# Tile-shaped transfers and a new start order in a graph-network layer with residual and layer norm (one Trainium2 core)

## The chip, the cores and the metric

The kernel runs on one core of a Trainium2 chip. The metric is the device time of one execution in microseconds. Three executions of the kernel before gave a median of 345.32 us (345.2 to 345.74).

A core has five engines with a program each: TensorE (PE in the profile), VectorE (DVE), ScalarE (ACT), GpSimd (POOL) and SyncE (SP). They meet through semaphores alone. Transfers between HBM and on-chip memory are issued by SP and ACT here (SPq and ACTq in the profile; one more by POOL at the start) and are carried out by the core's 16 DMA engines.

## The reference

There are 16 independent graphs of 512 nodes with 256 features. For each graph, with `x` of 512 x 256 and `adj` of 512 x 512:

```python
Xw = X @ Wv + bv
sj = Xw @ aw[:d, 0]
si = Xw @ aw[d:, 0]
e = leaky_relu(sj[:, None, :] + si[:, :, None] + ab[0], negative_slope=0.2)
alpha_matrix = A * exp(e)
transition = alpha_matrix / (sum(alpha_matrix, axis=-1, keepdims=True) + 1e-12)
for k in range(3):
    H = H + Xk @ Wk[k] + bk[k]
    Xk = einsum('bij,bjd->bid', transition, Xk)
out = layernorm(x + relu(H))        # over the 256 features, no affine part
```

All data are float32. The kernel folds `aw` into `Wv`: two columns `Wv @ aw[:d]` and `Wv @ aw[d:]` stand beside the columns of `Wk[0]`, so that `sj` and `si` come out of the same product as `X @ Wk[0]`.

## The kernel before

**Tiles.** A graph's 512 nodes stand in NT = 4 tiles of 128 partitions. Row (q, t, c), with q in 0..3, t in 0..3 and c in 0..31, of `x` or `out` lies in partition 32q + c of tile t: tile t is made of four blocks of 32 consecutive rows, one in each quarter of the partitions. Every product is made of three products of float32 split in a high and a low part (`split_product`, L371, lines L380 to L382; `hop1`, L423; `hop2`, L440).

**Order.** No scheduler is at work: each engine's program is written out by hand, the first graphs apart, then a loop over the graphs that overlaps one graph's hops with the next one's features. TensorE goes through its program without a choice; what it waits for is written beside each product.

**The start.** SP issues all large loads in one queue (L333 to L342): x of the first graph in four transfers, one for each quarter of the partitions (`load_res`, L295, each 32 partitions x 4 tiles x 1 KB), then `Wv`, `Wk[0]`, `Wk[2]` and `Wk[1]`, the adjacency matrix in pieces of 512 B (`load_a`), x of the second graph, and x of the third in pieces of 256 B (`load_x`). ACT issues `aw` (as one row), `bv` and `ab`; POOL issues `bk`. TensorE multiplies zeros meanwhile (`warm_up`, L470, three groups of 6, 4 and 3 products of 512 columns). Between the first two groups it spreads `aw` over the partitions by a product of ones and the row (`spread_aw`, L458), which ACT copies to `aw_row` (L640). After the second group `turn_natural` (L403) transposes x of the first graph, four tiles for each of two halves of the features. `sum_bias` (L463) sums `bk` and spreads `bv`. After the third group come `features_b(FIRST)` (x times `Wk[0]` and the two folded columns), `spread_si` and `features_a(FIRST)`. VectorE makes the folded columns (L856) once `Wv` and `aw_row` are there, then the low parts of x (L701) and of the folded columns (L863), and takes the first features from PSUM (L706). ACT makes the high parts, POOL the low parts of the weights.

**The end.** For the last graph `finish_last` (L824) leaves the second hop tile by tile, measures mean and variance by `bn_stats` and `bn_aggr`, tiles 0 and 1 first, then 2 and 3 together. POOL makes the inverse deviations (L946 to L948), ACT normalises tiles 0 and 1, VectorE tiles 2 and 3 (L845). `store_last` (L272) stores two tiles at a time, SP for partitions 0 to 63 and ACT for 64 to 127, each in two transfers of 32 partitions x 2 tiles x 1 KB: eight transfers of 64 KB.

**Another transfer that the prediction speaks of.** From the fourth graph on, SP writes one column of the features to HBM (`write_si`, L318: 16 partitions with 32 floats each, to a destination of 4 x 4 x 32) and reads it back in all partitions (`read_si`, L325).

Of the kernel before, what the change touches and what calls it, by code (L numbers as in the profile page):

```python
# [10 lines left out]
P = 128  # L11
# [3 lines left out]
WARM_UPS = (6, 4, 3)  # L15
# [39 lines left out]
def gnn_resnorm(nc, x, adj, Wv, bv, aw, ab, Wk, bk, out):  # L55
# [21 lines left out]
    with ExitStack() as ctx:  # L77
# [26 lines left out]
        aw_sb = sb("aw_sb", [1, 2 * D])  # L104
# [58 lines left out]
        aw_spread = sem("aw_spread")  # L163
        aw_kept = sem("aw_kept")
# [12 lines left out]
        x_loaded = [sem(f"x_loaded{s}") for s in range(2)]  # L177
        res_loaded = [sem(f"res_loaded{s}") for s in range(2)]
# [55 lines left out]
        aw_ps = si_ps[:, :]  # L234
# [51 lines left out]
        def _(sp):  # L286
# [46 lines left out]
            load_res(FIRST)  # L333
# [32 lines left out]
            sp.wait_ge(stored[1], 16 * NQ * (B // 2 + 1))  # L366
# [3 lines left out]
        def _(pe):  # L370
            def split_product(ps, c0, c1, n, t):  # L371

                for dt in range(DT):
                    if t == 0:
                        pe.wait_ge(xt_split, DT * n.at + dt + 1)
                        if n == FIRST and c0 == WA:
                            pe.wait_ge(w0_split, dt + 1)
# [80 lines left out]
            def spread_aw():  # L458
                pe.wait_ge(bias_ones_made, 1)
                pe.wait_ge(aw_loaded, 16)  # L460
                pe.matmul(aw_ps, ones[0:1, :], aw_sb[:, :], start=True, stop=True).then_inc(aw_spread, 1)  # L461

            def sum_bias():  # L463

                pe.wait_ge(bk_loaded, 16)
# [46 lines left out]
            spread_aw()  # L512
            warm_up(WARM_UPS[1])
# [3 lines left out]
            warm_up(WARM_UPS[2])  # L517
# [4 lines left out]
            pe.wait_ge(wa_split, 1)  # L522
# [11 lines left out]
        def _(act):  # L534
# [100 lines left out]
            act.dma_start(aw_sb[:, :], aw.rearrange("e o -> o e")).then_inc(aw_loaded, 16)  # L635
            act.dma_start(bv_sb[:, :], bv.rearrange("(o e) -> o e", o=1)).then_inc(bv_loaded, 16)
            act.dma_start(ab_col[:, :], ab.partition_broadcast(P)).then_inc(ab_loaded, 16)
            act.preload_act_table(ACT.Exp)
            act.wait_ge(aw_spread, 1)
            act.copy(aw_row[:, :, :].rearrange("p m e -> p (m e)"), aw_ps).then_inc(aw_kept, 1)  # L640
# [5 lines left out]
            act.wait_ge(dots_made, 2 * DT)  # L646
            act.copy(w_high[:, :, WA + D:], w_raw[:, :, WA + D:]).then_inc(folded_high_made, 1)
            act.wait_ge(bias_summed, 1)
            act.copy(bv_row[:, :], bv_ps).then_inc(bv_kept, 1)
            act.copy(bias_row[:, 0:D], bias_ps).then_inc(bias_sum_kept, 1)  # L650
            act.wait_ge(wa_loaded, 2 * 16)
            act.copy(w_high[:, :, 0:WA], w_raw[:, :, 0:WA]).then_inc(wa_high_made, 1)
# [384 lines left out]
```

## Time and profile before

| | |
|---|---|
| median of three runs | 345.32 us |
| the profiled execution | 346.31 us |
| its span, first to last instruction | 344.5 us |
| PE busy | 335.0 us, 97% of the span |
| DVE, ACT, POOL busy | 274.4, 256.9, 245.2 us |
| moved by DMA | 45.83 MB, 133 GB/s over the span |

The profile is of one execution. Busy time is the time in which an engine has an instruction at work; the chain that ended last follows the work back from the last instruction and says which engine each step belongs to. The column of the granted TensorE clock shows full speed over nearly the whole span; at the start the distance between products of one size tells more.

### The profile page before, as it was taken

Reading aid. Unit: us, or ns where it says so; the run is one execution under the profiler, and the core shown is the slowest. Engines: PE = TensorE matmul, PEld = TensorE weight load, DVE = VectorE, ACT = ScalarE, POOL = GpSimd, SP = SyncE. Lnnn points to the kernel's source line nnn. Section 1 sums busy time; section 2 is a strip of 40 time slices with the busy share of each in tenths; the row PEclk is TensorE's granted clock in tenths of the full one; section 3 lists DMA queues with packets and bytes.
Section 4 is the critical chain, followed back from the end, with each engine's and each line's share of the span. In section 5 each row is a group of like instructions: output and inputs, shape, how many; then the busy total and the mean of one; then the engine's idle time right before and its main releaser. Section 6 shows DMA issues by size and latency. Waiting matters only on the chain.

```text
span 344.5 us, 6868 instructions
## 1 busy us (share of the span) xinstructions
PE 335.0 (97%) x2351; PEld 311.3 (90%) x2351; DVE 274.4 (80%) x689; ACT 256.9 (75%) x603; POOL 245.2 (71%) x280
## 2 busy tenths in 40 slices
PE   8999999999999999999999999999999999999992
PEld 4879899898999999898999989899998989999992
DVE  1588899597987979798897979889797967877675
ACT  2485948769697896969689696968969695979741
POOL 2426786967779596877959687786959775686822
PEclk9999999999999999999999999999999999999997
DMA  7999935897658488776848767684737573222204
GB/s 199 196 184 186 151 66 136 127 197 124 155 133 145 127 139 192 122 169 136 146 126 146 171 122 185 132 163 118 138 95 124 141 127 100 88 61 67 61 3 122
DMA packets 85162, 45.83 MB, mean 133 GB/s; under 512 B 33411, under 2 KB 83335, under 8 KB 85128
## 3 DMA queue, kind: packets, MB, share of 16 engines
q1 hardware_dynamic: 84628, 45.13, 64.5%
q8 instruction: 18, 0.29, 0.4%
q10 hardware_dynamic: 468, 0.27, 0.2%
q14 instruction: 16, 0.13, 0.2%
q0 software_dynamic: 32, 0.00, 0.0%
HBM read 36.97 MB, written 8.42 MB: 132 GB/s over the span
## 4 chain that ended last, share of the span: by engine, by line
PE 94%; DVE 4%; issue 1%; POOLq 0%; POOL 0%; DVEq 0%
PE feat_ps L380 13%; PE feat_ps L381 13%; PE feat_ps L382 13%; PE hop_ps L434 8%; PE hop_ps L436 8%; PE hop_ps L435 8%; PE hop_ps L451 8%; PE hop_ps L454 8%; PE hop_ps L450 8%; PE feat_ps L476 2%; PE hop_ps L409 1%; DVE h L758 1%; PE si_ps L461 1%; DVE at L695 1%; DVE y L768 1%
## 5 line engine op out<-in xcount | busy, mean ns | idle before, releaser
L929 POOL TENSOR_TENSOR alpha_low<-expo,alpha_high 128x512 fp32r<-128x512 f32 x64 | 85.4, 1358 | 8.6 <-DVE alpha_high L733 8.6
L380 PE MATMUL feat_ps<-w_high,xt_high 128*128 128x512 f32 (+1 forms) x256 | 87.5, 342 | 0.3 <-DVE xw L706 0.2
L381 PE MATMUL feat_ps<-w_low,xt_high 128*128 128x512 f32 (+1 forms) x256 | 87.3, 341 | 0.0
L382 PE MATMUL feat_ps<-w_high,xt_low 128*128 128x512 f32 (+1 forms) x256 | 87.3, 341 | 0.0
L434 PE MATMUL hop_ps<-g_high,alpha_high 128*128 128x258 f32 x256 | 72.7, 284 | 0.4 <-DVE g L745 0.4
L436 PE MATMUL hop_ps<-g_high,alpha_low 128*128 128x258 f32 x256 | 72.4, 283 | 0.0
L435 PE MATMUL hop_ps<-g_low,alpha_high 128*128 128x256 f32 x256 | 72.0, 281 | 0.0
L916 POOL TENSOR_TENSOR g_low<-g,g_high 128x256 fp32r<-128x256 f32 x60 | 51.6, 860 | 28.1 <-ACT g_high L581 28.0
L451 PE MATMUL hop_ps<-g_high,alpha_low 128*128 128x256 f32 x240 | 67.1, 279 | 0.0
L454 PE MATMUL hop_ps<-g_low,alpha_high 128*128 128x256 f32 x240 | 67.1, 279 | 0.0
L450 PE MATMUL hop_ps<-g_high,alpha_high 128*128 128x256 f32 x240 | 67.0, 279 | 0.0
L768 DVE SCALAR_TENSOR_TENSOR y<-h,x_res 128x256 f32<-128x256 f32 x64 | 59.9, 935 | 3.8
L586 ACT ACTIVATE squares<-y,total 128x256 f32<-128x256 f32 x60 | 30.6, 510 | 41.0 <-DVE y L768 39.8
L380 PEld LDWEIGHTS feat_ps<-w_high,xt_high 128*128 128x128 f32 x256 | 48.7, 190 | 6.0 <-issue 0.5
L382 PEld LDWEIGHTS feat_ps<-w_high,xt_low 128*128 128x128 f32 x256 | 48.9, 191 | 5.8
L381 PEld LDWEIGHTS feat_ps<-w_low,xt_high 128*128 128x128 f32 x256 | 48.8, 191 | 5.3
L720 DVE TENSOR_TENSOR g_low<-feat_ps,g_high 128x256 fp32r<-128x256 f32 x64 | 26.5, 417 | 31.9 <-ACT xw L551 30.2
L434 PEld LDWEIGHTS hop_ps<-g_high,alpha_high 128*128 128x128 f32 x256 | 48.4, 189 | 0.6 <-DVE g L745 0.6
L435 PEld LDWEIGHTS hop_ps<-g_low,alpha_high 128*128 128x128 f32 x256 | 48.6, 190 | 0.0
L436 PEld LDWEIGHTS hop_ps<-g_high,alpha_low 128*128 128x128 f32 x256 | 48.4, 189 | 0.0
L451 PEld LDWEIGHTS hop_ps<-g_high,alpha_low 128*128 128x128 f32 x240 | 45.1, 188 | 0.8
L450 PEld LDWEIGHTS hop_ps<-g_high,alpha_high 128*128 128x128 f32 x240 | 45.0, 188 | 0.7
(88 smaller groups left out, 682.6 us busy)
## 6 DMA issues: line engine op xcount, KB each, us to landing
a_blk<-in_adj_dram SPq DMA_DIRECT2D x64, 256.0 KB, 5.3
x_res<-in_x_dram SPq DMA_DIRECT2D x64, 128.0 KB, 2.7
out_dram<-y SPq DMA_DIRECT2D x60, 128.0 KB, 2.9
x_blk<-in_x_dram SPq DMA_DIRECT2D x56, 128.0 KB, 4.3
si_row<-si_nodes SPq DMA_DIRECT2D x13, 256.0 KB, 3.6
w_raw<-in_L_gnn_Wk_dram SPq DMA_DIRECT2D x3, 256.0 KB, 4.2
wv_sb<-in_L_gnn_Wv_dram SPq DMA_DIRECT2D x1, 256.0 KB, 3.7
out_dram<-y SPq DMA_DIRECT2D x4, 64.0 KB, 1.8
```

The source lines that it names most:

```text
L380: pe.matmul(ps, xh, w_high[:, dt, c0:c1], start=(dt == 0), stop=False)
L381: pe.matmul(ps, xh, w_low[:, dt, c0:c1], start=False, stop=False)
L382: mm = pe.matmul(ps, xl, w_high[:, dt, c0:c1], start=False, stop=(dt == DT - 1))
L434: pe.matmul(ps[:, 0:D + 2], ah, g2_high[:, j, :], start=(j == 0), stop=False)
L435: pe.matmul(ps[:, 0:D], ah, g2_low[:, j, :], start=False, stop=False)
L436: mm = pe.matmul(ps[:, 0:D + 2], al, g2_high[:, j, :], start=False, stop=(j == NT - 1))
L450: pe.matmul(ps, ah, g1_high[:, j, :], start=(j == 0), stop=False)
L451: pe.matmul(ps, al, g1_high[:, j, :], start=False, stop=False)
L454: mm = pe.matmul(ps, ah, g1_low[:, j, :], start=False, stop=(j == NT - 1))
L768: dve.scalar_tensor_tensor(out=y[:, b.slot, t, :], in0=h[:, t % 2, :], scalar=0.0, in1=x_res[:, b.slot, t, :], op0=ALU.max, op1=ALU.add, a ...
L916: pool.tensor_tensor(g1_low[:, t, :], g1[:, t, :], g1_high[:, t, :].bitcast(F32), ALU.subtract).then_inc(g1_split, 1)
L929: pool.tensor_tensor(alpha_low[:, n.slot, j, :], expo[:, j, :], alpha_high[:, n.slot, j, :].bitcast(F32), ALU.subtract).then_inc(alpha_spl ...
```

## The change

Six parts, all at the two ends of the program:

- `aw` is no longer spread by a product. SP loads it into all 128 partitions of `aw_row` by one transfer of 256 KB that repeats the row, behind x and ahead of `Wv`. `bk` is issued by ACT now, behind `bv`.
- x of the first graph comes in four transfers, one for each tile (`load_first`), with a semaphore each, and `turn_natural(FIRST)` transposes tile after tile, both halves of the features each.
- The warm-up products are 8 and 6, where there were 6, 4 and 3.
- VectorE makes the low part of the first half of x ahead of the folded columns, and that of the second half behind them. ACT copies the biases ahead of the folded columns. The high and low parts of `Wk[2]` and `Wk[1]` are made by halves.
- At the end tile 2 has its moments, inverse deviation and normalisation on its own, ahead of tile 3's.
- The last graph's output is stored by one transfer for each tile: SP stores tiles 0 and 3, ACT tiles 1 and 2.

```diff
-WARM_UPS = (6, 4, 3)
+WARM_UPS = (8, 6)
...
-        def store_last(engine, queue, tiles):
-
-            for q in range(queue * NQ // 2, (queue + 1) * NQ // 2):
-                engine.dma_start(out_d[LAST.at, q][:, tiles],
-                                 y[q * Q:(q + 1) * Q, LAST.slot, tiles]).then_inc(stored[LAST.slot], 16)
+        def store_last(engine, t):
+
+            engine.dma_start(out[LAST.at].rearrange("(q t c) d -> t q c d", t=NT, c=Q)[t],
+                             y[:, LAST.slot, t]).then_inc(stored[LAST.slot], 16)
...
+            def load_first():
+                for t in range(NT):
+                    sp.dma_start(x_res[:, FIRST.slot, t], x[FIRST.at].rearrange("(q t c) d -> t q c d", t=NT, c=Q)[t]).then_inc(first_x_loaded[t], 16)
...
-            load_res(FIRST)
+            load_first()
+            sp.dma_start(aw_row[:, :, :].rearrange("p m e -> p (m e)"),
+                         aw.rearrange("e o -> (o e)").partition_broadcast(P)).then_inc(aw_loaded, 16)
             sp.dma_start(wv_sb[:, :, :], wv_d).then_inc(wv_loaded, 16)
...
             sp.wait_ge(normalised, NT * LAST.at + EARLY)
-            store_last(sp, 0, slice(0, EARLY))
-            sp.wait_ge(last_normalised, NT - EARLY)
-            store_last(sp, 0, slice(EARLY, NT))
+            store_last(sp, 0)
+            sp.wait_ge(last_normalised, 2)
+            store_last(sp, 3)
...
-                pe.wait_ge(res_loaded[n.slot], 16 * NQ)
-                after(pe, xt_split, DT * n.at)
-                for dt in range(DT):
-                    for t in range(NT):
+                if n == SECOND:
+                    pe.wait_ge(res_loaded[n.slot], 16 * NQ)
+                    pe.wait_ge(xt_split, DT * n.at)
+                for t in range(NT):
+                    if n == FIRST:
+                        pe.wait_ge(first_x_loaded[t], 16)
+                    for dt in range(DT):
                         mm = pe.transpose(natural_bank(dt)[:, t * P:(t + 1) * P], x_res[:, n.slot, t, dt::DT],
                                           ident[:, :])
-                    mm.then_inc(natural_turned, 1)
+                        if t == NT - 1:
+                            mm.then_inc(natural_turned, 1)
...
             warm_up(WARM_UPS[0])
-            spread_aw()
-            warm_up(WARM_UPS[1])
             pe.wait_ge(ident_made, 1)
             turn_natural(FIRST)
             sum_bias()
-            warm_up(WARM_UPS[2])
+            warm_up(WARM_UPS[1])
...
-            store_last(act, 1, slice(0, EARLY))
-            act.wait_ge(last_normalised, NT - EARLY)
-            store_last(act, 1, slice(EARLY, NT))
+            store_last(act, 1)
+            act.wait_ge(last_normalised, 1)
+            store_last(act, 2)
...
                 measure(LAST, 2)
+                dve.wait_ge(stats_made, 3)
+                gather_moments(LAST, (2,))
                 leave_hop2(LAST, 3)
                 add_residual(LAST, 3)
                 measure(LAST, 3)
-                dve.wait_ge(stats_made, NT)
-                gather_moments(LAST, range(EARLY, NT))
-
-                dve.wait_ge(inv_std_made, LAST.at + 2)
+                dve.wait_ge(stats_made, 4)
+                gather_moments(LAST, (3,))
                 for t in range(EARLY, NT):
+                    dve.wait_ge(inv_std_made, LAST.at + t)
...
+            low_x(FIRST, 0)
             dve.wait_ge(wv_loaded, 16)
-            dve.wait_ge(aw_kept, 1)
+            dve.wait_ge(aw_loaded, 16)
...
-            low_x(FIRST, 0)
-            low_x(FIRST, 1)
             dve.wait_ge(folded_high_made, 1)
             dve.tensor_tensor(w_low[:, :, WA + D:], w_raw[:, :, WA + D:], w_high[:, :, WA + D:].bitcast(F32),
                               ALU.subtract).then_inc(folded_split, 1)
+            low_x(FIRST, 1)
```

On TensorE the program of before begins as follows (`feat_ps<-warm` is a warm-up product, `si_ps<-aw_sb` the spreading of `aw`, `hop_ps<-ident,x_res` a transpose of x, `hop_ps<-bk_rows` and `bv_sb` the biases):

```order
L476 MATMUL feat_ps<-warm 128x512 [waits warm_made]
L476 MATMUL feat_ps<-warm 128x512 x5
L461 MATMUL si_ps<-aw_sb,ones 128x512 [waits aw_loaded,bias_ones_made]
L476 MATMUL feat_ps<-warm 128x512 [waits warm_made]
L476 MATMUL feat_ps<-warm 128x512 x3
L409 MATMUL hop_ps<-ident,x_res 128x128 [waits res_loaded0,ident_made]
L409 MATMUL hop_ps<-ident,x_res 128x128 x7
L466 MATMUL hop_ps<-bk_rows,ones 128x256 [waits bk_loaded]
L468 MATMUL hop_ps<-bv_sb,ones 128x256 [waits bv_loaded]
L476 MATMUL feat_ps<-warm 128x512 [waits warm_made]
L476 MATMUL feat_ps<-warm 128x512 x2
L380 MATMUL feat_ps<-w_high,xt_high 128x258 [waits w0_split,xt_split,folded_split]
```

And after the change, with one wait ahead of each tile's two transposes:

```order
L478 MATMUL feat_ps<-warm 128x512 [waits warm_made]
L478 MATMUL feat_ps<-warm 128x512 x7
L414 MATMUL hop_ps<-ident,x_res 128x128 [waits first_x_loaded0,ident_made]
L414 MATMUL hop_ps<-ident,x_res 128x128
L414 MATMUL hop_ps<-ident,x_res 128x128 [waits first_x_loaded1]
L414 MATMUL hop_ps<-ident,x_res 128x128
L414 MATMUL hop_ps<-ident,x_res 128x128 [waits first_x_loaded2]
L414 MATMUL hop_ps<-ident,x_res 128x128
L414 MATMUL hop_ps<-ident,x_res 128x128 [waits first_x_loaded3]
L414 MATMUL hop_ps<-ident,x_res 128x128
L468 MATMUL hop_ps<-bk_rows,ones 128x256 [waits bk_loaded,bias_ones_made]
L470 MATMUL hop_ps<-bv_sb,ones 128x256 [waits bv_loaded]
```

The product with `aw` and the second group of warm-up products are gone from ahead of the transposes, and the one wait for x has become four.

On SP the program of before begins with these transfers (the shape is that of the destination, the innermost number in floats):

```order
L297 DMA x_res<-in_x_dram 32x4x256 x4
L334 DMA wv_sb<-in_L_gnn_Wv_dram 128x512
L335 DMA w_raw<-in_L_gnn_Wk_dram 128x2x256
L337 DMA w_raw<-in_L_gnn_Wk_dram 128x2x256 x2
L293 DMA a_blk<-in_adj_dram 32x16x128 x4
L297 DMA x_res<-in_x_dram 32x4x256 x4
L289 DMA x_blk<-in_x_dram 32x16x64 x4
```

After the change:

```order
L293 DMA x_res<-in_x_dram 128x1x256 x4
L334 DMA aw_row<-in_L_gnn_aw_dram 128x512
L336 DMA wv_sb<-in_L_gnn_Wv_dram 128x512
L337 DMA w_raw<-in_L_gnn_Wk_dram 128x2x256
L339 DMA w_raw<-in_L_gnn_Wk_dram 128x2x256 x2
L289 DMA a_blk<-in_adj_dram 32x16x128 x4
L297 DMA x_res<-in_x_dram 32x4x256 x4
L285 DMA x_blk<-in_x_dram 32x16x64 x4
```

The first four transfers have 128 partitions and one tile each instead of 32 partitions and four tiles (their source in HBM is 4 blocks of 32 rows), and a transfer of 256 KB has come in behind them.

At the end of SP's program the transfers change shape as follows (ACT's end changes alike):

```order
 L330 DMA out_dram<-y 32x4x256 [waits normalised]
 L330 DMA out_dram<-y 32x4x256 x3
-L275 DMA out_dram<-y 32x2x256 [waits normalised]
-L275 DMA out_dram<-y 32x2x256
-L275 DMA out_dram<-y 32x2x256 [waits last_normalised]
-L275 DMA out_dram<-y 32x2x256
+L271 DMA out_dram<-y 4x32x256 [waits normalised]
+L271 DMA out_dram<-y 4x32x256 [waits last_normalised]
```

Four transfers of 32 x 2 pieces of 1 KB have become two of 4 x 32 pieces of 1 KB.

## Rows read from the trace of the kernel before

**Rows 1.** The page, part 4: the chain that ended last, by engine.
```profile
PE 94%; DVE 4%; issue 1%; POOLq 0%; POOL 0%; DVEq 0%
```

**Rows 2.** The chain in order of time, 0 to 20 us: start us, us, what.
```profile
1.32 2.93 PE feat_ps L476 x6
4.25 2.00 PE si_ps L461 x2
6.25 2.00 PE feat_ps L476 x4
8.26 1.71 PE hop_ps L409 x8
9.96 1.15 PE hop_ps L466 x2
...
11.97 1.58 PE feat_ps L476 x3
13.54 0.21 PE feat_ps L380
...
17.21 0.12 PE feat_ps L381
```

**Rows 3.** The timeline, 0 to 26 us: start us, us, engine, line, what.
```profile
0.74 1.86 SPq L297 DMA_DIRECT2D x_res<-in_x_dram  x4
...
17.82 1.29 DVE L695 STREAM_TRANSPOSE at<-a_blk 128x512 f32<-128x512 f32 x2
```

**Rows 4.** The tile x_res, 0 to 3 us: time from issue to landing.
```profile
DMA to landing us min/median/max: 2.4/2.9/3.6
```

**Rows 5.** The page, part 3: SP's queue: packets, MB, share of 16 engines.
```profile
q1 hardware_dynamic: 84628, 45.13, 64.5%
```

**Rows 6.** DMA issues of the whole span: count, KB each, median us to landing.
```profile
a_blk<-in_adj_dram SPq DMA_DIRECT2D x64, 256.0 KB, 5.3
x_res<-in_x_dram SPq DMA_DIRECT2D x64, 128.0 KB, 2.7
out_dram<-y SPq DMA_DIRECT2D x60, 128.0 KB, 2.9
x_blk<-in_x_dram SPq DMA_DIRECT2D x56, 128.0 KB, 4.3
si_row<-si_nodes SPq DMA_DIRECT2D x13, 256.0 KB, 3.6
w_raw<-in_L_gnn_Wk_dram SPq DMA_DIRECT2D x3, 256.0 KB, 4.2
wv_sb<-in_L_gnn_Wv_dram SPq DMA_DIRECT2D x1, 256.0 KB, 3.7
out_dram<-y SPq DMA_DIRECT2D x4, 64.0 KB, 1.8
...
si_nodes<-si_block SPq DMA_DIRECT2D x13, 2.0 KB
```

**Rows 7.** DMA, 0 to 2.6 us: busy tenths in 40 slices; SP's queue.
```profile
DMA  0000000000000000000000000008696578767598
...
q1 hardware_dynamic: 204, 0.19, 24.4%
```

**Rows 8.** DMA, 340.4 to 344.5 us: busy tenths in 40 slices; SP's and ACT's queues.
```profile
DMA  0000000027879999897569989899840000000000
...
q1 hardware_dynamic: 320, 0.26, 27.4%
q10 hardware_dynamic: 320, 0.26, 19.1%
```

**Rows 9.** The timeline, 340 to 346 us.
```profile
340.46 1.86 SPq L275 DMA_DIRECT2D out_dram<-y  x4
...
340.75 0.74 DVE L845 TENSOR_SCALAR y<-y,moments,inv_std 128x256 f32<-128x256 f32 x2 [1.08 <-POOL inv_std L947]
```

More of the change, by code:

```diff
@@ L177, in gnn_resnorm @@
         x_loaded = [sem(f"x_loaded{s}") for s in range(2)]
+        first_x_loaded = [sem(f"first_x_loaded{t}") for t in range(NT)]
         res_loaded = [sem(f"res_loaded{s}") for s in range(2)]
@@ L361, in _ @@
             sp.wait_ge(normalised, NT * LAST.at + EARLY)
-            store_last(sp, 0, slice(0, EARLY))
-            sp.wait_ge(last_normalised, NT - EARLY)
-            store_last(sp, 0, slice(EARLY, NT))
+            store_last(sp, 0)
+            sp.wait_ge(last_normalised, 2)
+            store_last(sp, 3)
             sp.wait_ge(stored[0], 16 * NQ * (B // 2))
-            sp.wait_ge(stored[1], 16 * NQ * (B // 2 + 1))
+            sp.wait_ge(stored[1], 16 * NQ * (B // 2 - 1) + 16 * NT)
         @block.tensor
@@ L375, in split_product @@
                         pe.wait_ge(xt_split, DT * n.at + dt + 1)
-                        if n == FIRST and c0 == WA:
-                            pe.wait_ge(w0_split, dt + 1)
+                        if n == FIRST:
+                            pe.wait_ge(w0_split if c0 == WA else wa_split, dt + 1)
                     xh = xt_high[:, slot3(n), dt, t * P:(t + 1) * P]
@@ L456, in hop2, with sum_bias @@
                     mm.then_inc(hop2_done, 1)
-            def spread_aw():
+            def sum_bias():
                 pe.wait_ge(bias_ones_made, 1)
-                pe.wait_ge(aw_loaded, 16)
-                pe.matmul(aw_ps, ones[0:1, :], aw_sb[:, :], start=True, stop=True).then_inc(aw_spread, 1)
-            def sum_bias():
                 pe.wait_ge(bk_loaded, 16)
@@ L645, in _ @@
                 act.copy(w_high[:, dt, WA:WA + D], w_raw[:, dt, WA:WA + D]).then_inc(w0_high_made, 1)
-            act.wait_ge(dots_made, 2 * DT)
-            act.copy(w_high[:, :, WA + D:], w_raw[:, :, WA + D:]).then_inc(folded_high_made, 1)
             act.wait_ge(bias_summed, 1)
@@ L650, in _ @@
             act.copy(bias_row[:, 0:D], bias_ps).then_inc(bias_sum_kept, 1)
+            act.wait_ge(dots_made, 2 * DT)
+            act.copy(w_high[:, :, WA + D:], w_raw[:, :, WA + D:]).then_inc(folded_high_made, 1)
             act.wait_ge(wa_loaded, 2 * 16)
-            act.copy(w_high[:, :, 0:WA], w_raw[:, :, 0:WA]).then_inc(wa_high_made, 1)
+            for dt in range(DT):
+                act.copy(w_high[:, dt, 0:WA], w_raw[:, dt, 0:WA]).then_inc(wa_high_made, 1)
             leaky(FIRST, 0)
@@ L765, in add_residual @@
                     after(dve, stored[b.slot], 16 * NQ * b.pair)
-                    dve.wait_ge(res_loaded[b.slot], 16 * NQ * (b.pair + 1))
+                    after(dve, res_loaded[b.slot], 16 * NQ * (b.pair + b.slot))
                 dve.wait_ge(hop_out, hop2_left(b, t))
@@ L985, in iteration @@
                     mean_shift(b, slice(0, EARLY))
-                    inverse_std(b, 1, slice(EARLY, NT))
+                    inverse_std(b, 1, slice(2, 3))
+                    inverse_std(b, 2, slice(3, 4))
             pool.memset(warm[:, :].bitcast(F32), 0.0).then_inc(warm_made, 1)
-            pool.dma_start(bk_rows[:, :], bk).then_inc(bk_loaded, 16)
             pool.memset(ident[:, :], 0.0).then_inc(ident_zeroed, 1)
@@ L1004, in _ @@
                                    w_high[:, dt, WA:WA + D].bitcast(F32), ALU.subtract).then_inc(w0_split, 1)
-            pool.wait_ge(wa_high_made, 1)
-            pool.tensor_tensor(w_low[:, :, 0:WA], w_raw[:, :, 0:WA], w_high[:, :, 0:WA].bitcast(F32),
-                               ALU.subtract).then_inc(wa_split, 1)
+            for dt in range(DT):
+                pool.wait_ge(wa_high_made, dt + 1)
+                pool.tensor_tensor(w_low[:, dt, 0:WA], w_raw[:, dt, 0:WA], w_high[:, dt, 0:WA].bitcast(F32),
+                                   ALU.subtract).then_inc(wa_split, 1)
             for j in range(NT):
```

10 lines of the change are left out of this document (2 added, 8 removed).

## The prediction

> **What bounds the kernel now.** I read the chain of waits by engine first: 94% of it is TensorE [rows 1]. Nothing in the change touches the steady loop over the graphs, so a gain or a loss can only come from the start, before TensorE has real products, and from the end, after its last one. So I read the chain in order of time next [rows 2]. From 1.32 to 13.54 us TensorE goes through its preparations without waiting for anything: six warm-up products, the spreading of `aw`, four more, the eight transposes of x, the biases (9.96 to 11.97), three more; the first features start at 13.54. There the reader is to see the clock too: products of 258 columns follow each other at 0.21 us at 13.54 and at 0.12 us at 17.21. That is 1.2 GHz and about 2.15 columns per ns, so the lower of the clock's two levels and then the upper (2.4 GHz). Third, the end: the stores go out from 340.46 on, the last two tiles are normalised from 340.75 to 341.49 [rows 9], packets move from about 341.2 (slice 8 of 40, each 0.1025 us) to 343.5 [rows 8], and the span ends at 344.5. The last 2 us are transfers alone. Fourth, because both ends are to get transfers of a new shape, I read the packet counts.
>
> **How wide a transfer runs.** SP's queue moved 84628 packets [rows 5]. Its issues [rows 6] with the piece sizes that the kernel gives (512 B for `a_blk`, 256 B for `x_blk`, 1 KB for `x_res`, `out` and `w_raw`, 2 KB for `si_row` and `wv_sb`, 128 B for `si_nodes`) make 64 x 512 + 64 x 128 + 60 x 128 + 56 x 512 + 13 x 128 + 3 x 256 + 128 + 4 x 64 + 13 x 16 = 80336 pieces of data. 4292 packets are left over. The 265 transfers other than `si_nodes` take 16 each, 4240, if each closes with one packet on each of the 16 DMA engines. 52 are left for the 13 writes of `si_nodes`: 4 each. So I read that this write ran on 4 of the 16 engines, though it has 16 pieces. It is the only one on this queue whose side in HBM is opened by a dimension of 4 (4 x 4 x 32); all others are opened by 32 or more on both sides. The new transfers are of just this kind: 4 x 32 x 256 in HBM, 128 partitions on chip. I take it that they run on 4 engines each, and that these are the same four, because no row shows transfers of one queue on different sets.
>
> The Trainium skill (DMA: Bandwidth & Descriptors, section Why a DMA increments its semaphore by 16 and not by 1) says that a transfer runs on the largest number of engines, up to 16, that divides the outermost count of both sides, and on the lowest-numbered ones. The first half agrees with the 4 closing packets above; the second half no row here shows, and it speaks against the rival of different fours below.
>
> **The end.** All four stores together are 512 KB, 512 pieces of 1 KB. On four engines that is 128 on each. What one piece costs an engine: in the tail ACT's queue kept 16 engines busy for 19.1% of 4.1 us, 12.5 us for 256 pieces, 49 ns; SP's 27.4%, 18.0 us, 70 ns [rows 8]. (The 64 closing packets in each are left in.) The loads at the start are like the first: 24.4% of 2.6 us x 16 = 10.2 us for 204 packets, 50 ns [rows 7]. I take 49 ns, which two of the three rows give, and keep 70 as the upper end. 128 x 49 ns = 6.3 us from 341.2, so the last packet goes at 347.5 instead of 343.5: **+4.0 us**. At 70 ns it is 9.0 us and +6.7. The 1.0 us behind the last packet stays.
>
> The other edits at the end cost nothing: one more wait and one `bn_aggr` on VectorE ahead of tile 3, one more small group on POOL, four issues fewer. Tile 3 is normalised at about 341.5 as before, within some tenths, and the four engines are busy with the other three tiles until 341.2 + 96 x 0.049 = 345.9. That cover is over 3 us thick. If it is gone (wide transfers), those edits are worth the issue time of the last of SP's four stores, about 0.4 us (1.86 / 4, [rows 9]), as a gain.
>
> **The start.** Four steps on TensorE's path.
> - Warm-up: 6 products took 2.93 and 3 took 1.58 [rows 2], 0.45 each and 0.23 once. Eight take 3.8: until 5.15.
> - x: the four issues go out between 0.74 and 2.60 [rows 3], the first packet at 1.76 (slice 27 of 40, each 0.065 us, [rows 7]). Before, the last of the four landed about 3.6 us after its issue at 2.1, at 5.8 [rows 3, 4]. On four engines a tile is 32 pieces x 50 ns = 1.6 us: the last packets of the tiles go at 3.4, 5.0, 6.6 and 8.2. With 0.6 us for landing (an estimate: it has to lie within the 1.0 us behind the last packet at the end) the fourth tile is there at 8.8. TensorE waits for it, and its last two transposes (1.71 / 8 = 0.21 each) end at 9.2 instead of 9.96.
> - Biases 2.0 us as before: until 11.2. Six products 2.93: until 14.1. The first features start at 14.1 instead of 13.54. So the 2.0 us that the product with `aw` gives back, and the product groups that move, are eaten by the wait for x.
> - Features: 24 products. Before, they took 13.54 to 17.45, with the clock rising at about 15.8. If it rises there again, as TensorE is busy without a break from 11.2 on, 8 products at 0.215 and 16 at 0.12 end at 17.7. **+0.2 us.**
>
> VectorE is not later than that: the folded columns can begin when `Wv` has landed (behind x and `aw` on the four engines, 8.2 + 2 x 0.8 + 0.6, about 10.4) and need about 1.9 us; the low part of the second half of x then ends at about 14, and is wanted 0.65 us after the first features. The repeated row of `aw` is 256 KB more in the queue; `si_row` is of the same shape and lands in 3.6 us [rows 6]. The adjacency behind it is taken up by VectorE at 17.82 [rows 3]; in the four engines' queue it comes up to 2 us later than before, which that time just covers. Bounds for the start: -1.0 (the clock rises early, below) and +2.9 (x at 70 ns a piece lands at 11.3, 2.6 later).
>
> **The sum**, against the profiled execution: 346.31 + 4.0 + 0.2 = 350.5. That execution lies 1.0 above the median of the runs shown, 345.32, so I predict **349.5**. The likeliest case's own range is 347.5 to 352.
>
> **Rivals.**
> - *Wide transfers.* The new shapes spread over 16 engines as the old ones did. For: both sides have 128 rows, and 80336 pieces in 265 other transfers did so. Against: the 4 closing packets of `si_nodes`, whose 16 rows were not spread either. Then x is there at 5.8, transposes end at 6.9, biases at 8.9, six products at 11.8, the features end at 16.4 (1.0 earlier), the end gains 0.4: 343.9, faster. The same comes from a rule of the Trainium skill (DMA: Bandwidth & Descriptors, Anatomy of one DMA): a transfer costs about 2.0 us fixed and little for its bytes, so fewer and larger stores would be better. Here the 64 KB stores landed in 1.8 us [rows 6], which agrees with it, but all of them were wide.
> - *Different fours.* Each transfer takes four other engines. The fourth tile of x lands at 2.1 + 1.0 + 1.6 + 0.6 = 5.3 and the start gains 1.0; the last store ends at 341.5 + 1.0 + 1.6, 0.6 later than 343.5: 344.9, about even.
> - *An early clock.* Eight products without a break bring the upper level before the transposes and it holds until the features. For: nothing but those eight products; before, 6 did not do it. Against: TensorE now waits for x between 5.6 and 8.8. The features then wait for the low parts of x and the biases, and the gain stops at 1.0 us: 348.3.
> - *Slow pieces.* 70 ns at both ends: +6.7 and up to +2.6, about 353 to 354. For: SP's half of the stores ran so. Against: that half had all 16 engines on 32 partitions at a time.
>
> **Chances.** The forecast 0.60, early clock 0.14, slow pieces 0.11, wide 0.10, different fours 0.05. A measurement of this kernel tells about 0.2%, 0.7 us, from no change. Faster: 0.12 (wide, and part of different fours); the same: 0.03; slower: 0.85. The range 346.0 to 353.0 holds the forecast, the early clock and half of the slow pieces, 0.80.
>
> **What would show it.** In the profile after: the packets at the end last some 6 us instead of 2.3, at a quarter of the busy share, and SP waits for the stores until about 348; ACT's queue has 8 closing packets for its two stores, not 32. At the start the transposes come in four pairs with gaps, the last pair at about 9. If the pairs follow without a gap before 7 us, the width is wrong, and with it the sign. If the width is right but the tail is 9 us, the price of a piece was. If the first features start at 0.12 us, the clock step was.

## The result, and the profile after

The changed kernel takes 359.33 us (median of 4 runs, 358.64 to 360.08), the kernel before beside it on the same chip 345.53 (345.2 to 346.63). The ratio is 1.0394, interval 1.0362 to 1.0426: 13.8 us slower. The forecast was 349.5 with a range up to 353.0. The sign and the width, four DMA engines for each of the new transfers, were right; both terms of the sum were too small, the one of the start by far, because steps in it failed.

The page of the kernel after, parts 3 and 4: a queue's packets, MB and share of 16 engines; the chain that ended last, by engine.

```profile
q1 hardware_dynamic: 84668, 45.39, 62.2%
q10 hardware_dynamic: 416, 0.27, 0.3%
...
PE 84%; DVE 6%; DMA 3%; ACT 1%; issue 1%; SPq 1%; POOL 1%; POOLq 0%; DVEq 0%
```

TensorE has 84% of the chain instead of 94% [rows 1]; VectorE, transfers and ScalarE have come into it. The packets follow from the counting rule of the prediction: from 84628 [rows 5], the four loads of x close with 4 packets instead of 16 (-48), SP sends two stores that close with 4 instead of four that close with 16 (-56), and the row of `aw` brings 128 pieces and 16 closing packets (+144). That makes 84668, the number on the page.

The span of the profiled execution is 357.6 us instead of 344.5. Four marks, read from the timelines, cut it into stretches (the other columns are the experiments below):

| us from the start of the span | before | after | e1 | e2 | e3 | e4 | e5 | e6 | e7 | e8 | e9 | e10 |
|---|---|---|---|---|---|---|---|---|---|---|---|---|
| first features begin | 13.34 | 18.33 | 18.79 | 12.40 | 12.40 | 13.34 | 19.70 | 19.00 | 18.75 | 12.33 | 11.53 | 17.39 |
| scores are spread | 17.96 | 23.69 | 24.14 | 17.14 | 17.16 | 17.87 | 24.59 | 24.47 | 24.07 | 16.09 | 16.11 | 23.09 |
| second graph's adjacency: its first tile is turned (VectorE) | 31.97 | 39.23 | 38.16 | 31.18 | 31.22 | 31.90 | 38.63 | 38.51 | 39.61 | 30.13 | 30.14 | 37.13 |
| last tile normalised | 341.49 | 348.86 | 347.79 | 340.76 | 340.82 | 341.40 | 348.18 | 348.12 | 349.21 | 339.72 | 339.75 | 346.63 |
| span ends | 344.5 | 357.6 | 350.9 | 349.3 | 343.9 | 349.3 | 351.1 | 352.6 | 362.9 | 342.6 | 342.6 | 349.5 |

Between the third and the fourth mark nothing moves by more than 0.15 us in any column. The loss is 7.3 us ahead of the steady loop (31.97 to 39.23) and 5.7 us behind the last normalised tile (3.0 to 8.7 us). The prediction had 0.2 and 4.0. The changed kernel, e1, e6 and e7 have the same program up to the last stores; in these four executions the steady loop begins at 38.16 to 39.61, so the loss at the start is 6.2 to 7.6 us.

**The start.** The timeline of the kernel after, from 3 to 24 us: start us, us, engine, line, what [idle before <- what ended it].

```profile
5.18 0.47 PE L414 MATMUL hop_ps<-ident,x_res 128*128 128x128 f32 x2 [0.32 <-DMA x_res<-in_x_dram]
8.36 0.70 PE L414 MATMUL hop_ps<-ident,x_res 128*128 128x128 f32 x2 [2.71 <-DMA x_res<-in_x_dram]
10.40 0.70 PE L414 MATMUL hop_ps<-ident,x_res 128*128 128x128 f32 x2 [1.34 <-DMA x_res<-in_x_dram]
12.65 0.70 PE L414 MATMUL hop_ps<-ident,x_res 128*128 128x128 f32 x2 [1.55 <-DMA x_res<-in_x_dram]
...
18.33 0.39 PE L382 MATMUL feat_ps<-w_high,xt_high 128*128 128x258 f32 x1
18.78 2.72 POOL L1006 TENSOR_TENSOR w_low<-w_raw,w_high 128x512 fp32r<-128x512 f32 x2 [0.52 <-ACT w_high L650]
18.80 1.55 DVE L867 CUSTOM_DVE_ANT_0 scratch<-bv_row,aw_row 128x256 f32<-128x256 f32 x1
20.39 1.39 DVE L867 CUSTOM_DVE_ANT_0 scratch<-bv_row,aw_row 128x256 f32<-128x256 f32 x1
22.21 1.42 DVE L704 TENSOR_TENSOR xw<-feat_ps,bias_row 128x258 f32<-128x258 f32 x4
23.69 0.65 PE L425 MATMUL si_ps<-ident,xw 128*128 128x128 f32 x4 [1.96 <-DVE xw L704]
```

The transposes, one block of eight at 8.26 before [rows 2], now stand in four pairs, each behind a wait for its tile of x; the tiles come 3.2, 2.0 and 2.2 us apart. Below them two products of VectorE with the bias take 1.55 and 1.39 us while GpSimd makes the low parts of the other weights, and TensorE then waits 1.96 us for `xw`.

The chain of the kernel after in order of time, 0 to 30 us: start us, us, what.

```profile
3.88 11.49 DMA wv_sb<-in_L_gnn_Wv_dram
...
15.39 0.42 DVE scratch L856
...
18.28 0.60 DVE xt_low L699
...
18.88 1.47 DVE scratch L867
...
24.57 0.23 PE feat_ps L383
...
25.04 0.39 PE feat_ps L382
25.43 0.43 PE feat_ps L383
...
28.42 0.26 PE feat_ps L384
```

`Wv` is under way for 11.49 us (3.7 before, [rows 6]) and VectorE cannot begin the folded columns until 15.39. The last four rows show the clock: products of 512 columns go from 0.23 us, the upper of the two levels (2.4 GHz), to 0.43, the lower (1.2 GHz), behind TensorE's 1.96 us of idleness, and back at 28.42.

DMA of the kernel after, 0 to 13 us: busy tenths in 40 slices of 0.325 us; issues, with KB and us to landing.

```profile
DMA  0000000102222614665968999999999999999999
...
w_raw<-in_L_gnn_Wk_dram SPq DMA_DIRECT2D x3, 256.0 KB, 11.3
...
aw_row<-in_L_gnn_aw_dram SPq DMA_DIRECT2D x1, 256.0 KB, 11.1
wv_sb<-in_L_gnn_Wv_dram SPq DMA_DIRECT2D x1, 256.0 KB, 11.5
```

From 2.9 to 4.2 us, while x comes with little beside it, the sixteen engines together are two tenths busy, where the same load before reached five to nine [rows 7]. The row of `aw` and the weights behind it in the queue land 11 us after their issue.

**The end.** DMA of the kernel after, 348 to 358 us, 40 slices of 0.25 us; the two queues' packets, MB, share of 16 engines.

```profile
DMA  0000121222222222223221302222222221000000
GB/s 0 0 0 0 29 25 41 70 57 86 78 94 98 94 98 90 98 90 86 29 20 20 25 16 53 74 94 82 86 90 98 98 86 61 29 0 0 0 0 0
...
q10 hardware_dynamic: 264, 0.26, 10.0%
q1 hardware_dynamic: 264, 0.26, 9.0%
```

There are 528 packets, 512 pieces and 4 closing packets for each of the four stores, where the tail before had 640 [rows 8]. They run from 349.0 to 356.7, 7.7 us instead of 2.3, and never above 98 GB/s. In the middle, from 352.75 to 354.0, the rate falls to 16 to 29. The engines are not idle there: of the 43 packets between 352.6 and 354.1, ACT's 15 take 280 ns each (17.5% of 16 engines x 1.5 us) and SP's 28 take 61. Over the whole tail a packet takes 58 ns ((10.0% + 9.0%) of 16 x 10 us, for 528).

### The profile page after: what moved, and what is told of

Its sections match the earlier page's. It is cut to its first block, busy times and chain, and to the rows that moved or that the text cites. A ratio compares the mean times of both kernels' runs of the same rounds, so it can differ in the third digit from the quotient of the medians.

```text
span 357.6 us, 6865 instructions
## 1 busy us (share of the span) xinstructions
PE 334.8 (94%) x2350; PEld 310.8 (87%) x2350; DVE 277.0 (77%) x689; ACT 256.5 (72%) x603; POOL 245.7 (69%) x282
## 3 DMA queue, kind: packets, MB, share of 16 engines
q1 hardware_dynamic: 84668, 45.39, 62.2%
## 4 chain that ended last, share of the span: by engine, by line
PE 84%; DVE 6%; DMA 3%; ACT 1%; issue 1%; SPq 1%; POOL 1%; POOLq 0%; DVEq 0%
PE feat_ps L382 12%; PE feat_ps L383 12%; PE feat_ps L384 12%; PE hop_ps L440 8%; PE hop_ps L457 8%; PE hop_ps L460 8%; PE hop_ps L442 8%; PE hop_ps L456 8%; PE hop_ps L441 8%; DMA wv_sb<-in_L_gnn_Wv_dram 3%; DVE scratch L867 1%; SPq L293 1%; DVE scratch L856 1%; DVE xw L704 1%; DVE expo L726 1%
## 5 line engine op out<-in xcount | busy, mean ns | idle before, releaser
L766 DVE SCALAR_TENSOR_TENSOR y<-h,x_res 128x256 f32<-128x256 f32 x64 | 58.6, 915 | 3.7
## 6 DMA issues: line engine op xcount, KB each, us to landing
wv_sb<-in_L_gnn_Wv_dram SPq DMA_DIRECT2D x1, 256.0 KB, 11.5
```

Source lines behind the costliest of these rows:

```text
L766: dve.scalar_tensor_tensor(out=y[:, b.slot, t, :], in0=h[:, t % 2, :], scalar=0.0, in1=x_res[:, b.slot, t, :], op0=ALU.max, op1=ALU.add, a ...
```

## The experiments

The theory is the prediction's own: the shape of a transfer's list sets its engines, and all of the loss comes from that. The rivals are that the order of the work at either end costs it, the row of `aw` by the queue, or the third tile's own normalisation.

**e1, e2, e3: the width given back, in the changed kernel.** e1 stores the last graph as before, two tiles at a time by quarters of 32 partitions; e2 loads x by quarters with one wait; e3 has both.

```diff
# e1
-            engine.dma_start(out[LAST.at].rearrange("(q t c) d -> t q c d", t=NT, c=Q)[t],
-                             y[:, LAST.slot, t]).then_inc(stored[LAST.slot], 16)
+            for q in range(queue * NQ // 2, (queue + 1) * NQ // 2):
+                engine.dma_start(out_d[LAST.at, q][:, tiles],
+                                 y[q * Q:(q + 1) * Q, LAST.slot, tiles]).then_inc(stored[LAST.slot], 16)
# e2
-                for t in range(NT):
-                    sp.dma_start(x_res[:, FIRST.slot, t], x[FIRST.at].rearrange("(q t c) d -> t q c d", t=NT, c=Q)[t]).then_inc(first_x_loaded[t], 16)
+                for q in range(NQ):
+                    sp.dma_start(x_res[q * Q:(q + 1) * Q, FIRST.slot], res_d[FIRST.at, q]).then_inc(first_x_loaded[0], 16)
```

> The changed kernel (359.3 us) with only the last stores given back their old shape, eight transfers of 32 partitions x 2 tiles. Width theory (the new stores run on 4 of 16 DMA engines): the time from the first store's issue to the end falls from 9.6 us to about 4.0, so 359.3 - 5.6 = 353.7 us; the start stays as it is. Rival (the end is longer because of fewer, larger transfers or of tile 2's own normalisation, not of the width): 358 to 359.5 us.

> The changed kernel with only x of the first graph given back its old shape, four transfers of 32 partitions x 4 tiles, all waited for at once; aw's repeated row stays in the queue behind them. Width theory: x lands at about 6 us instead of 12.6, Wv at about 8 instead of 15.4, the first features start at about 12 instead of 18.3, and the steady loop begins 7 us earlier: about 352 us. Rival (the start is late because of aw's 256 KB in the queue and the new order on VectorE and POOL): 357 us or more.

> Both shapes given back; what is left of the change is aw by the queue, 8 + 6 warm-up products, the new order of the splits and tile 2 normalised on its own. Width theory: the two gains add, 359.3 - 7.2 - 5.6 = 346.5, and less if the missing product with aw pays: 344 to 346.5 us. Rival: 355 us or more.

Measured: e1 352.72 us, ratio to before 1.0209 (1.0158 to 1.026). e2 350.53, 1.0147 (1.0096 to 1.0197). e3 345.63, 1.000 (0.9969 to 1.0032). With the width given back at one end that end's loss is gone and the other's stays: the table has a tail of 3.1 us in e1 and 8.5 in e2, and the steady loop at 38.16 and 31.18. e1 and e2 lie 1.0 and some 1.5 us below what was expected; in e1 the start was 1.1 us shorter than in the changed kernel's profiled execution, for a reason that the clock gives (below). With both, the order, the row of `aw`, the warm products and the third tile's own normalisation cost nothing together that these runs can tell. They also gain almost nothing, though e3's transposes stand 2.3 us earlier than before. Of that, 1.3 us go to six warm products ahead of the features where there were three (2.93 and 1.65 us); where more of it went is the matter of e8.

**e4, e5: the narrow transfers alone, in the kernel before.** e4 stores the last graph's tiles one by one, with the waits of the changed kernel, e5 loads x by tiles and still waits for all of them at once; nothing else is changed.

```diff
# e4
-            for q in range(queue * NQ // 2, (queue + 1) * NQ // 2):
-                engine.dma_start(out_d[LAST.at, q][:, tiles],
-                                 y[q * Q:(q + 1) * Q, LAST.slot, tiles]).then_inc(stored[LAST.slot], 16)
+            engine.dma_start(out[LAST.at].rearrange("(q t c) d -> t q c d", t=NT, c=Q)[t],
+                             y[:, LAST.slot, t]).then_inc(stored[LAST.slot], 16)
# e5
-            load_res(FIRST)
+            for t in range(NT):
+                sp.dma_start(x_res[:, FIRST.slot, t], x[FIRST.at].rearrange("(q t c) d -> t q c d", t=NT, c=Q)[t]).then_inc(res_loaded[FIRST.slot], 16)
```

> The kernel before (345.5 us) with only its last stores by tile, four transfers of 128 partitions (4 x 32 x 256 in HBM). Width theory: 345.5 + 5.6 = 351 us. Rival (it is tile 2's own normalisation or the order at the end): 345 to 346 us.

> The kernel before with one edit: the first graph's x comes in four transfers of a tile, still waited for all at once; attention row, order and stores as before. Width theory: the tiles' pieces share four DMA engines and Wv waits behind them there, so Wv lands at 13 to 15 us instead of about 7, the spread of the first scores moves from 17.96 to 22 to 24 us, and the time is 350 to 352 us (4.5 to 6.5 above before; somewhat less than the 7.3 us that the changed kernel lost at its start, since the attention row's repeated pieces are not in the queue). Rival (the attention row by the queue or the new order made the loss at the start): 346 us or less.

Measured: e4 350.98 us, 1.015 (1.0099 to 1.0202), where 351 was expected; that is 4.8 us above the kernel before beside it, and its tail is 7.9 us against the changed kernel's 8.7. e5 352.56, 1.0198 (1.0152 to 1.0243), 0.6 above the range that was given: the shape of the load alone costs 6.8 us. The timeline of e5:

```profile
14.38 1.95 PE L410 MATMUL hop_ps<-ident,x_res 128*128 128x128 f32 x8 [6.12 <-DMA x_res<-in_x_dram]
...
15.36 0.43 DVE L857 CUSTOM_DVE_ANT_0 scratch<-wv_sb,aw_row 128x256 f32<-128x256 f32 x1 [14.35 <-DMA wv_sb<-in_L_gnn_Wv_dram]
...
24.59 0.65 PE L420 MATMUL si_ps<-ident,xw 128*128 128x128 f32 x4 [0.52 <-DVE xw L707]
```

TensorE waits for x until 14.38 and VectorE for `Wv` until 15.36. The row of `aw` is not in this queue, and x still comes later than in the changed kernel (12.65), so that row is not what slows x.

**e6, e7: other widths for the changed kernel's stores.** e6 stores each tile by four transfers of 32 rows, e7 by two of 64 rows; order and waits stay.

```diff
# e6
-            engine.dma_start(out[LAST.at].rearrange("(q t c) d -> t q c d", t=NT, c=Q)[t],
-                             y[:, LAST.slot, t]).then_inc(stored[LAST.slot], 16)
+            for q in range(NQ):
+                engine.dma_start(out_d[LAST.at, q][:, t],
+                                 y[q * Q:(q + 1) * Q, LAST.slot, t]).then_inc(stored[LAST.slot], 16)
# e7
+            for half in range(2):
+                engine.dma_start(out[LAST.at].rearrange("(q t c) d -> t q c d", t=NT, c=Q)[t][2 * half:2 * half + 2],
+                                 y[64 * half:64 * half + 64, LAST.slot, t]).then_inc(stored[LAST.slot], 16)
```

> The changed kernel with one edit: each tile of the last graph is stored by four transfers of 32 rows (16 transfers in all), in the same order and after the same waits. Width theory: all 16 engines work, the end after the last normalised tile is again about 4 us, and the time is 352 to 353.5 us, that of the run with the old store shape (352.7). Rival (a store for every tile costs by itself, or the last tiles' normalisation does): 357 to 360 us.

> The changed kernel with one edit: each tile of the last graph is stored by two transfers of 64 rows, a list that opens with 2 instead of 4. If the number that opens the list sets the number of engines, and the engines are the lowest ones for every transfer, two engines carry all 512 pieces, 256 each: at 50 to 60 ns a piece 12.8 to 15.4 us instead of 7.6, and the time is 364 to 367.5 us. Rival a (the two halves go to different engines, or the pieces alone decide): about 359.4 us, no change. Rival b (engines are given out by rows): below 356 us.

Measured: e6 354.26 us, 1.0257 (1.0201 to 1.0313); e7 363.40, 1.0519 (1.0471 to 1.0568). DMA of e7, 348 to 363 us, 40 slices of 0.375 us:

```profile
DMA  0000111101111111111111111111111111111000
GB/s 0 0 0 3 14 25 30 38 30 49 33 44 38 41 46 41 30 44 25 49 49 49 46 46 49 49 49 46 49 46 49 49 46 49 49 46 36 14 0 0
DMA packets 528, 0.52 MB, mean 35 GB/s; under 512 B 16, under 2 KB 528, under 8 KB 528
...
q1 hardware_dynamic: 264, 0.26, 5.5%
q10 hardware_dynamic: 264, 0.26, 5.5%
```

e7 has twice as many stores as the changed kernel and the same 16 closing packets (528 in all), two for each of the eight, so each runs on two engines. 5.5% of 16 x 15 us is 13.2 us for each queue's 264 packets, 50 ns a packet; 528 of them on two engines make 13.2 us, and the packets run from 349.1 to 362.2. Were the two halves of a tile on different pairs, it would be 6.6. The list's opening number sets the count, and it is the same engines each time: the rival "different fours" falls by this. The median lies 0.6 us below the expected range, the profiled execution (364.74) inside it.

The Trainium skill (DMA: Bandwidth & Descriptors, section Why a DMA increments its semaphore by 16 and not by 1) has the rule: the largest number up to 16 that divides the outermost count of both sides, on the lowest-numbered engines. The first half agrees with e7's 16 closing packets; of the second, e7's 13.1 us show that the engines are the same each time, and no run here shows which they are.

e6 is 1.5 us above e1. All its transfers are wide (768 packets in the tail, 256 of them closing ones) but its tail is 4.5 us, not 3.1. The timeline of e6 gives the reason:

```profile
347.20 3.61 SPq L272 DMA_DIRECT2D out_dram<-y  x8
```

Eight issues take SP 3.61 us, where e1's four take 1.76, so the last is issued 2.7 us behind the last normalised tile instead of 0.8. That more than covers the 1.4 us: by these rows it is the number of issues that costs, not the speed of the packets. The expected 352 to 353.5 had left it out.

**e10: x alone on its four engines.** e5 with SP holding `Wv` and all behind it until x has landed.

```diff
+            sp.wait_ge(res_loaded[FIRST.slot], 16 * NT)
             sp.dma_start(wv_sb[:, :, :], wv_d).then_inc(wv_loaded, 16)
```

> The kernel before with x by tiles (352.6 us in that run, where TensorE's wait for x ended at 14.38 us and a tile took 2.3 to 3.9 us), and SP issues Wv and everything behind it only after x has landed, so that x has the four engines to itself. If the slow pace comes from the weights' and adjacency's pieces that share the four engines, a tile takes 1.6 us (32 pieces at 50 ns), x is there at 8.5 to 9.5 us, the weights follow in 4 to 5 us on all engines, Wv lands at 12.5 to 14, and the first features start at 16 to 17.5 us instead of 19.70. Rival (pieces of a load on four engines take 70 ns or more by themselves): x is there at 11 us or later, Wv at 15 or later, and the features start at 18.5 us or later. The time: 349 to 350.5 us by the first, 351.5 to 354 by the second.

Measured: 351.11 us, 1.0166 (1.0118 to 1.0213), between the two. DMA of e10, 1 to 9 us, 40 slices of 0.2 us, and its timeline:

```profile
DMA  0000004311122222100101310022222222222222
GB/s 0 0 0 10 0 0 61 31 21 31 56 72 92 92 92 72 31 26 0 26 6 26 41 5 0 15 72 97 102 92 97 97 97 92 97 102 92 97 92 87
```

```profile
10.95 1.95 PE L411 MATMUL hop_ps<-ident,x_res 128*128 128x128 f32 x8 [4.16 <-DMA x_res<-in_x_dram]
...
13.56 0.42 DVE L858 CUSTOM_DVE_ANT_0 scratch<-wv_sb,aw_row 128x256 f32<-128x256 f32 x1 [12.56 <-DMA wv_sb<-in_L_gnn_Wv_dram]
```

While pieces flow they go at 92 to 102 GB/s, so 128 KB take about 1.35 us: a piece is no dearer than was taken (at 97 GB/s, 1 KB on each of four engines is 42 ns). But from 4.2 to 6.2 us, behind the first tile, SP's queue moves 35 packets, where 189 pass in the 2 us that follow. At that pace 35 take 0.4 us, so this hole costs about 1.6; without it x would be there at about 9.3, by this estimate, where the prediction had 8.8. e5 has the same hole (30 packets). In the changed kernel 153 pass in the same 2 us, but these include pieces of the row of `aw`, so there it cannot be told. With the hole x is there at 10.95, and what e5 adds, 3.4 us, comes with the weights and the adjacency that it issues behind x. That they hold x up on the four engines themselves is argued from the widths; the edit shows that they hold it up. The hole fits neither theory. 83 of the 128 packets in it are small ones of ACT's queue; whether these have to do with it no run tests. The slow stretch at the end of the changed kernel is of another kind, as its few packets are long. What causes either no run here settles.

**e8: the bias ahead of GpSimd's low parts.** e3, and GpSimd waits for the finished bias row before it makes the low parts of the other weights.

```diff
+            pool.wait_ge(bias_made, 1)
             for dt in range(DT):
                 pool.wait_ge(wa_high_made, dt + 1)
```

> The changed kernel with wide loads and stores (345.6 us), and GpSimd waits for the finished bias row before it makes the low parts of the other weights. If the two long bias products on VectorE (1.38 us each instead of 0.42) are slow because GpSimd works beside them, they fall to 0.42, the bias is there near 13.5 instead of 15.5 us, and the spread of the first scores comes at 16.6 to 16.8 instead of 17.16 us, bounded by the products ahead of it; the time is 345.0 to 345.4 us, at the edge of what can be told. Rival (they are slow for another reason): the products stay at 1.38 us, the low parts come late, and the features after them wait: 346.5 to 348 us.

The timelines of e3 and of e8:

```profile
12.26 2.70 POOL L1007 TENSOR_TENSOR w_low<-w_raw,w_high 128x512 fp32r<-128x512 f32 x2 [1.12 <-ACT w_high L651]
12.45 1.38 DVE L868 CUSTOM_DVE_ANT_0 scratch<-bv_row,aw_row 128x256 f32<-128x256 f32 x1
...
13.87 1.38 DVE L868 CUSTOM_DVE_ANT_0 scratch<-bv_row,aw_row 128x256 f32<-128x256 f32 x1
...
14.29 0.29 PE L383 MATMUL feat_ps<-w_high,xt_high 128*128 128x258 f32 x1
...
17.16 0.65 PE L426 MATMUL si_ps<-ident,xw 128*128 128x128 f32 x4 [0.90 <-DVE xw L705]
```

```profile
9.25 1.82 POOL L1003 TENSOR_TENSOR w_low<-w_raw,w_high 128x256 fp32r<-128x256 f32 x2 [7.09 <-ACT w_high L643]
9.65 0.82 DVE L857 CUSTOM_DVE_ANT_0 scratch<-wv_sb,aw_row 128x256 f32<-128x256 f32 x1
...
12.37 0.42 DVE L868 CUSTOM_DVE_ANT_0 scratch<-bv_row,aw_row 128x256 f32<-128x256 f32 x1
12.83 0.42 DVE L868 CUSTOM_DVE_ANT_0 scratch<-bv_row,aw_row 128x256 f32<-128x256 f32 x1
...
12.87 0.29 PE L383 MATMUL feat_ps<-w_high,xt_high 128*128 128x258 f32 x1
...
13.73 2.53 POOL L1008 TENSOR_TENSOR w_low<-w_raw,w_high 128x512 fp32r<-128x512 f32 x2 [2.67 <-DVE bias_row L875]
...
16.09 0.65 PE L426 MATMUL si_ps<-ident,xw 128*128 128x128 f32 x4 [0.52 <-DVE xw L705]
```

Measured: 344.69 us (12 runs), before 345.74 (17 runs), ratio 0.9974, interval 0.9949 to 0.9998. The two products fall from 1.38 to 0.42 us, so GpSimd's work beside them was their price. The spread comes 1.07 us earlier and the steady loop 1.09, more than the 0.4 to 0.6 that was expected, and only part of that is the products': TensorE's wait for `xw` falls from 0.90 to 0.52 us, which is 0.38. The other 0.7 is the clock and 0.07 us of an earlier x. The features of e8 leave the lower level behind their second product, those of e3 behind their ninth, though TensorE's program up to there is the same; the rows at 12.87 and 14.29 show products of 0.29 us, the upper level, where the lower has 0.42. Why the clock rose earlier no run here shows. In the changed kernel, where TensorE waits 1.96 us for `xw`, the products beside GpSimd are part of the loss by the timelines, though no run mends them there alone: the kernel before has the two products at 0.42, and GpSimd's low part behind them:

```profile
12.41 0.42 DVE L868 CUSTOM_DVE_ANT_0 scratch<-bv_row,aw_row 128x256 f32<-128x256 f32 x1 [0.69 <-ACT bv_row L649]
...
13.67 2.38 POOL L1006 TENSOR_TENSOR w_low<-w_raw,w_high 128x1024 fp32r<-128x1024 f32 x1 [1.28 <-ACT w_high L652]
```

The Trainium skill (SBUF — State Buffer, section SBUF: two separate sides) says that VectorE with two inputs in that memory and GpSimd share a pair of ports, which one instruction holds to its end. e3 agrees: a half of GpSimd's work takes 1.35 us, and each product lasts 1.38.

**e9: the same for the folded columns.** e8, GpSimd's first low parts wait for the four column products as well, and three warm products stand ahead of the features instead of six.

```diff
-WARM_UPS = (8, 6)
+WARM_UPS = (8, 3)
...
+            pool.wait_ge(dots_made, 2 * DT)
             for dt in range(DT):
                 pool.wait_ge(w0_high_made, dt + 1)
```

> The changed kernel with wide loads and stores and with GpSimd's wait for the bias row (344.7 us), and GpSimd also waits for the four column products before the low parts of the first weights, with three warm products instead of six ahead of the features. If GpSimd's work beside VectorE is what makes two of the four column products 0.83 us long, all four take 0.42, the last ends at 10.4 instead of 11.3, the low part of the first weight half is there near 11.3, the features begin at 11.2 to 11.5 instead of 12.33, the spread of the first scores comes 0.5 to 1.0 us earlier than 16.09, and the time is 343.7 to 344.3 us. Rival (two of the products are long for another reason): they stay at 0.8, GpSimd's two low parts then come after 11.4, the features begin at 12.3 or later, and the time is 344.7 to 345.8 us. A third way: with three warm products fewer the upper clock comes later, and the features lose what they gained: no change from 344.7.

The timeline of e9:

```profile
9.66 0.43 DVE L857 CUSTOM_DVE_ANT_0 scratch<-wv_sb,aw_row 128x256 f32<-128x256 f32 x1
...
11.53 0.55 PE L383 MATMUL feat_ps<-w_high,xt_high 128*128 128x258 f32 x1 [0.26 <-DVE w_low L862]
...
13.63 0.29 PE L383 MATMUL feat_ps<-w_high,xt_high 128*128 128x258 f32 x1
...
16.11 0.65 PE L426 MATMUL si_ps<-ident,xw 128*128 128x128 f32 x4 [0.52 <-DVE xw L705]
```

Measured: 344.74 us (12 runs), before 345.81, ratio 0.9984 (0.9958 to 1.001). The third product of e9 is 0.43 where that of e8 was 0.82, and the features begin 0.8 us earlier. But they run at the lower clock until 13.63, nine products of them, and the spread comes at 16.11 as in e8. So the time is that of the third way that was written down: what the order won the clock took back. That the three missing warm products are the reason is not shown, as e3 with all six stood at the lower clock until 14.2.

e8 and e9 are the versions that come out ahead: 14.6 us under the changed kernel, and about 1.0 us under the kernel before by the medians. For e8 the interval ends just short of one, for e9 it holds one; 0.3% is too little to be called faster.

## Why the prediction was right or wrong

**Right: the width.** Four engines for the new shape, read from 52 packets that were left over, and the same four each time. The closing packets show the four (528 in the tail), e1 to e5 show that the shape is the cost at either end, and e7 that the engines are the same each time, there two. "Wide transfers" (343.9) has its test in e3: 345.63, no change, so that rival's sum was 1.7 us too low as well.

**Wrong in size: the end, +4.0.** It is +5.7, from 3.0 to 8.7 us behind the last normalised tile. The failed term is the 6.3 us for 128 pieces on each engine: the packets last 7.7, at 58 ns each on the mean. 49 ns is the price where they flow, e7 has 50; that it holds to the end did not come true, as in the middle the rate falls to 16 to 29 GB/s for 1.25 us and some pieces take 280 ns. Why is open. The other 0.4 us is the start of the packets: 0.1 us behind the last normalised tile where before they began 0.3 ahead of it [rows 8, 9].

**Wrong: the start, +0.2.** It is +7.3. By its steps:
- Warm-up until 5.15: the first transposes began at 5.18. Right.
- The fourth tile of x at 8.8: TensorE waited until 12.65. This step failed, by 3.9 us, and it failed in the overlap: the transfers behind x were taken to wait their turn. They do not: with them behind it x is there 3.4 us later (e5, 14.38) than without (e10, 10.95). Alone, x still came 2.15 us later than 8.8, of which the hole is about 1.6. How the changed kernel's 3.9 us divide between the two is not measured.
- Biases 2.0 us and six products 2.93: 13.28 to 18.2. Right, and that alone puts the features at 18.2.
- `Wv` at "about 10.4" and VectorE "not later than that": this step failed too, by 5 us. `Wv` came at 15.36, and the folded columns were ready at 18.28. So two chains end within 0.1 us of each other, and by these rows repairing either alone would have gained nothing.
- Features in 3.6 us with the clock rising among them: they took 3.4, at the upper clock nearly from the first. The direction of that miss was a gain.
- Costed at nothing without being named: the other weights' high and low parts in halves. Before, GpSimd waited for ScalarE's whole high part, and its own began at 13.67, behind the bias products; in halves it starts beside them. The bias row was ready at 22.2 and TensorE stood still for 1.96 us, where it was 0.52 before. With GpSimd held back until the bias row is there, e8 has 0.52 again.
- Not foreseen: that idleness sends the clock down for the next eight products, 0.43 instead of 0.23 us each, which is the 1.5 us between +5.7 at the spread and +7.3 in the steady loop. e7, with 1.92 us of idleness, also needs 15.54 us from the spread to the steady loop; the kernel before and the nine other runs, where TensorE idled 0.52 to 0.95 us, need 14.0 to 14.1. So in e1 (0.79 us) the steady loop stands 1.07 us earlier than in the changed kernel, though its spread is 0.45 later.

**The rivals.** "Slow pieces" (353 to 354) came nearest in the sum and was wrong in its reason: where pieces flow they take 42 to 50 ns. "Different fours" falls by e7. "Early clock" happened in part and gave back far less than it lost. None put the start above +2.9, because all of them took what stands behind x in the queue to leave x alone.

## What to carry to other kernels

Before a transfer is cut in another way, look at the number that opens each side's list: at 4 it ran on four engines here, and what was queued behind it came late with it, as a transfer on all sixteen has a part on the same four. A load still under way delays those behind it and is delayed by them, so the cost is to be sought at the last consumer of the whole queue, not at the transfer itself. And where a step is cut in halves so that it can begin earlier, look at what it will then run beside: on VectorE and GpSimd that doubled or more than tripled the neighbour's products, and TensorE's idle time cost once more in clock.

## What the runs showed of the hardware

- A wide transfer behind narrow ones is held up with them: `Wv` took 3.7 us behind the wide load of x [rows 6], 11.5 behind the same 512 KB on four engines and the row of `aw` (12.0 in e5, without the row), and 2.7 in e10, where it was issued after x had landed.
- On four engines the rate does not pass 102 GB/s (e10), on two 49 (e7), with the same 42 to 50 ns a piece.
- Behind the first narrow transfer of a queue the rate can fall: in e10 and e5 to 35 and 30 packets of SP's in 2.0 us, at the end of the changed kernel for 1.25 us in which ACT's packets take 280 ns each. It was not seen in e7, and the cause stays open.
- VectorE's product of two 256-column inputs takes 0.42 us alone, 0.82 beside GpSimd's 256-column low part and 1.38 beside its 512-column one.
- Sixteen stores of 32 KB end 1.4 us later than eight of 64 KB that carry the same bytes on the same sixteen engines; eight issues on a queue take 3.6 us there and four 1.8 (e6, e1).
- The same program does not meet the upper clock at the same product each time: e3 and e8 have the same TensorE program up to the features, and leave the lower level behind the ninth and the second of them.
